# Text tiles with the head pair innermost, queries loaded by batch, and a new order of the Sync queue

## What was changed

Four things are changed together.

- The text tiles `ext`, `Rq`, `tprob` and `far_prob` hold the four pairs innermost (`[P, x, 4]` instead of `[P, 4, x]`). A skewed read is then one run for each partition instead of four; the engines read and write with a stride of four elements where they work along `x`.
- The queries are kept in DRAM by batch, and loaded as plain rows into a new tile `q_rows`, two loads a batch instead of four. ScalarE copies them into the diagonal blocks at p = 4 and 5; for the first two batches VectorE does it in the stage before.
- In the Sync queue, a skewed store is issued first in its row, and the skewed load of the same half between the row's two transposes. Before, a store came at the end of a row and its load at the end of the next.
- A small one: `top_ready` is dropped, and `maxes_ready` counts four a row.

```diff
-    qT = [m.sb(f"qT_{s}", [P, PAIRS, T], F16) for s in "hl"]
+    qT = [m.sb(f"qT_{s}", [P, B, PAIRS, NQ], F16) for s in "hl"]
...
-            sp.dma_start(scr["q"][s], qT[s][:, :, :].rearrange("p m t -> p (m t)")).then_inc(q_stored, 16)
+            sp.dma_start(scr["q"][s].rearrange("b p f -> p b f"), qT[s][:, :, :, :].rearrange("p b m q -> p b (m q)")).then_inc(q_stored, 16)
...
+        self.rows = m.sb("q_rows", [P, 2, 2, PAIRS, NQ], F16)
...
     def load(self, sp, b):
         for s in range(2):
-            for e in range(2):
-                h = slice(e * HD, (e + 1) * HD)
-                src = self.q[s].rearrange("p (m t) -> p m t", m=PAIRS)[h, :, b * NQ:(b + 1) * NQ]
-                sp.dma_start(self.tiles[b % 2][s][h, :, h], src).then_inc(self.loaded, 16)
+            sp.dma_start(self.rows[:, b % 2, s, :, :].rearrange("p m q -> p (m q)"), self.q[s, b]).then_inc(self.loaded, 16)
+
+    def block(self, b, s, e):
+        h = slice(e * HD, (e + 1) * HD)
+        return self.tiles[b % 2][s][h, :, h], self.rows[h, b % 2, s, :, :]
...
         work.vector(dve)
+        dve.wait_ge(queries.zeroed, 4)
+        dve.wait_ge(queries.loaded, 64)
+        for b in range(2):
+            for s in range(2):
+                for e in range(2):
+                    dst, src = queries.block(b, s, e)
+                    dve.tensor_copy(dst, src).then_inc(queries.ready, 1)
...
-    ext = [m.sb(f"rel_ext{i}", [P, 4, EXT]) for i in range(2)]
-    Rq = [m.sb(f"rel_q{i}", [P, 4, TXT]) for i in range(2)]
-    tprob = [m.sb(f"tprob{i}", [P, 4, KV]) for i in range(2)]
-    far_prob = m.sb("far_prob", [P, 4, 2, TXT])
+    ext = [m.sb(f"rel_ext{i}", [P, EXT, 4]) for i in range(2)]
+    Rq = [m.sb(f"rel_q{i}", [P, TXT, 4]) for i in range(2)]
+    tprob = [m.sb(f"tprob{i}", [P, KV, 4]) for i in range(2)]
+    far_prob = m.sb("far_prob", [P, 2, TXT, 4])
...
+    QUERIES_AT = (4, 5)
+    SKEW_SCORES_AT, SKEW_PROBS_AT = (1, 2), (5, 6)
...
             for e in range(2):
-                skewed = bass.AP(tensor=rows.tensor, offset=rows.offset + e * NQ * 4 * PAD + 1,
-                                 ap=[[4 * PAD + 1, NQ], [PAD, 4], [1, NREL - 2]])
-                sp.dma_start(tprob[half][e * NQ:(e + 1) * NQ, :, TI + 1:KV - 1], skewed).then_inc(pb_loaded[half], 16)
+                skewed = bass.AP(tensor=rows.tensor, offset=rows.offset + e * NQ * 4 * PAD + 4,
+                                 ap=[[4 * PAD + 4, NQ], [1, 4 * (NREL - 2)]])
+                sp.dma_start(tprob[half][e * NQ:(e + 1) * NQ, TI + 1:KV - 1, :].rearrange("q x m -> q (x m)"),
+                             skewed).then_inc(pb_loaded[half], 16)
...
             for p in range(PAIRS):
                 r = b * 8 + p
+                if p in SKEW_SCORES_AT:
+                    store_scores(b, SKEW_SCORES_AT.index(p))
+                if p in SKEW_PROBS_AT:
+                    store_probs(b, SKEW_PROBS_AT.index(p))
                 if r + 2 < LAST:
-                    turn_prob(r + 2)
+                    turn_high(r + 2)
+                if p in SKEW_SCORES_AT:
+                    load_scores(b, SKEW_SCORES_AT.index(p))
+                if p in SKEW_PROBS_AT:
+                    load_probs(b, SKEW_PROBS_AT.index(p))
+                if r + 2 < LAST:
+                    turn_low(r + 2)
                 for j in pieces_at(r)[2]:
                     turn_ctx(b + 1, j)
-                if p == 0:
-                    store_scores(b, 0)
-                elif p == 1:
-                    load_scores(b, 0)
-                    store_scores(b, 1)
+                if p == 1 and b:
+                    sp.wait_ge(td_ready, 2 * b)
+                    load_v(vt_at, vi_at)
...
-                elif p == 4:
-                    store_probs(b, 0)
-                elif p == 5:
-                    load_probs(b, 0)
-                    store_probs(b, 1)
-                    if left > 1:
-                        sp.wait_ge(csplit_lo, prepared)
-                        context.load(sp, nat_at, nat_tail_at)
-                elif p == 6:
-                    load_probs(b, 1)
+                if p == 5 and left > 1:
+                    sp.wait_ge(csplit_lo, prepared)
+                    context.load(sp, nat_at, nat_tail_at)
...
             for q in range(4):
-                mm = pe.transpose(M1[0:KV, q * P:(q + 1) * P], tprob[half][:, q, :], ident[:, :])
+                mm = pe.transpose(M1[0:KV, q * P:(q + 1) * P], tprob[half][:, :, q], ident[:, :])
...
+                if p in QUERIES_AT and left > 1:
+                    half = QUERIES_AT.index(p)
+                    act.wait_ge(ta_ready, 2 * b + 2)
+                    act.wait_ge(queries.loaded, (b + 3) * 32)
+                    for e in range(2):
+                        dst, src = queries.block(b + 2, half, e)
+                        act.activation(dst, src, ACT.Copy).then_inc(queries.ready, 1)
```

More of the change, by code:

```diff
@@ L314, in _ @@
                 job = Q + 2 * pair + n
-                hi(job + 1, qT[0][:, pair, n * 512:(n + 1) * 512], bank[:, job % 8, :], SCALE * SA / (SA * SW))
+                hi(job + 1, qT[0][:, n * (B // 2):(n + 1) * (B // 2), pair, :], bank[:, job % 8, :].rearrange("p (b q) -> p b q", q=NQ),
+                   SCALE * SA / (SA * SW))
         weight(4)
@@ L355, in _ @@
                     job = Q + 2 * u + n
-                    dst = [q[:, bass.ds(i * 4 + u, 1), n * 512:(n + 1) * 512] for q in qT]
-                    lo(i * 8 + (job + 1), dst[1], bank[:, job % 8, :].unsqueeze(1), dst[0], SCALE * SA / (SA * SW))
+                    dst = [q[:, n * (B // 2):(n + 1) * (B // 2), i * 4 + u, :] for q in qT]
+                    lo(i * 8 + (job + 1), dst[1], bank[:, job % 8, :].rearrange("p (b q) -> p b q", q=NQ), dst[0], SCALE * SA / (SA * SW))
         for i in range(0, PAIRS):
@@ L470, in __init__ @@
         self.tiles = [[m.sb(f"q_diag_{n}{i}", [P, PAIRS, P], F16) for n in "hl"] for i in range(2)]
+        self.rows = m.sb("q_rows", [P, 2, 2, PAIRS, NQ], F16)
         self.q = q
         self.zeroed = m.sem("q_diag_zeroed")
-        self.loaded = m.sem("q_diag_loaded")
+        self.loaded = m.sem("q_rows_loaded")
+        self.ready = m.sem("q_diag_ready")
     def zero(self, pool):
@@ L512, in _ @@
         first_load(sp)
-        sp.wait_ge(queries.zeroed, 4)
         for b in range(2):
@@ L612, in cross_attention @@
     maxes_ready = m.sem("maxes_ready")
-    top_ready = m.sem("top_ready")
     negmax_ready = m.sem("negmax_ready")
@@ L683, in store_scores @@
             sp.wait_ge(ext_ready, 2 * (2 * b + half + 1))
-            sp.dma_start(scr["skew_r"][b, half], ext[half][:, :, :].rearrange("q m x -> q (m x)")).then_inc(ext_stored, 16)
+            sp.dma_start(scr["skew_r"][b, half], ext[half][:, :, :].rearrange("q x m -> q (x m)")).then_inc(ext_stored, 16)
         def load_scores(b, half):
@@ L690, in load_scores @@
             for e in range(2):
-                skewed = bass.AP(tensor=rows.tensor, offset=rows.offset + e * NQ * 4 * EXT + NQ - 1,
-                                 ap=[[4 * EXT - 1, NQ], [EXT, 4], [1, TXT]])
-                sp.dma_start(Rq[half][e * NQ:(e + 1) * NQ, :, :], skewed).then_inc(r_loaded[half], 16)
+                skewed = bass.AP(tensor=rows.tensor, offset=rows.offset + e * NQ * 4 * EXT + 4 * (NQ - 1),
+                                 ap=[[4 * EXT - 4, NQ], [1, 4 * TXT]])
+                sp.dma_start(Rq[half][e * NQ:(e + 1) * NQ, :, :].rearrange("q x m -> q (x m)"), skewed).then_inc(r_loaded[half], 16)
         def store_probs(b, half):
             sp.wait_ge(tp_ready, 2 * (2 * b + half + 1))
-            sp.dma_start(scr["skew_p"][(b % 2) * 2 + half].rearrange("q (m x) -> q m x", m=4)[:, :, MAXREL:MAXREL + TXT],
-                         tprob[half][:, :, 0:TXT]).then_inc(p_stored, 16)
+            sp.dma_start(scr["skew_p"][(b % 2) * 2 + half][:, 4 * MAXREL:4 * (MAXREL + TXT)],
+                         tprob[half][:, 0:TXT, :].rearrange("q x m -> q (x m)")).then_inc(p_stored, 16)
         def load_probs(b, half):
@@ L705, in load_probs, with turn_high @@
             for e in range(2):
-                skewed = bass.AP(tensor=rows.tensor, offset=rows.offset + e * NQ * 4 * PAD + 1,
-                                 ap=[[4 * PAD + 1, NQ], [PAD, 4], [1, NREL - 2]])
-                sp.dma_start(tprob[half][e * NQ:(e + 1) * NQ, :, TI + 1:KV - 1], skewed).then_inc(pb_loaded[half], 16)
-        def turn_prob(r):
+                skewed = bass.AP(tensor=rows.tensor, offset=rows.offset + e * NQ * 4 * PAD + 4,
+                                 ap=[[4 * PAD + 4, NQ], [1, 4 * (NREL - 2)]])
+                sp.dma_start(tprob[half][e * NQ:(e + 1) * NQ, TI + 1:KV - 1, :].rearrange("q x m -> q (x m)"),
+                             skewed).then_inc(pb_loaded[half], 16)
+        def turn_high(r):
             if r == 0:
@@ L717, in turn_prob, with turn_low @@
             sp.dma_start_transpose(PT[r % 2][0][:, :, :], prob_s[r % 2][0][:, :]).then_inc(pt_loaded[r % 2], 16)
```

(96 more changed lines are left out.)

## The program it belongs to

```python
q = _heads(x @ Wq)                       # 16 heads of 64
# text: 77 rows
sim = jnp.einsum('bihd,bjhd->bhij', q, k) * SCALE
dist = jnp.clip(jnp.arange(TEXT)[None, :] - jnp.arange(nq)[:, None], -MAXREL, MAXREL) + MAXREL
sim = sim + jnp.einsum('bihd,ijd->bhij', q, rel_k[dist]) * SCALE
attn = jax.nn.softmax(sim, axis=-1)
out = jnp.einsum('bhij,bjhd->bihd', attn, v)
out = out + jnp.einsum('bhij,ijd->bihd', attn, rel_v[dist])
# image: 16 rows, audio: the other 1508 rows
out = out + stream(Wk_ip, Wv_ip, ctx_i) * (jnp.tanh(alpha) + 1.0)
out = out + stream(Wk_ap, Wv_ap, ctx_a) * (jnp.tanh(beta) + 1.0)
return out.reshape(b, nq, INNER) @ Wo + bo
```

## Where the time went without the edit

| | |
|---|---|
| time, median of 3 runs | 1770.03 us (1767.89 to 1772.36) |
| time of the profiled execution | 1761.19 us |
| its span | 1759.4 us |
| granted TensorE clock, mean | 0.959 |
| TensorE matmul busy | 1597.7 us (91%) |
| VectorE busy | 1020.5 us (58%) |
| ScalarE busy | 777.8 us (44%) |
| GpSimd busy | 688.2 us (39%) |
| DMA packets, bytes | 631322, 229.23 MB |
| of these under 512 B | 594643 |

### Its profile

The page is one execution under the profiler, slowest core; times in us unless marked ns, Lnnn a source line. Parts: engine busy times, 40 slices in busy tenths (PEclk is TensorE's granted clock), DMA queues, the critical chain, the costliest instruction groups (busy, mean ns, idle before and its releaser), DMA issues. The chain is left out here.

```text
span 1759.4 us, 32892 instructions
## 1 busy us (share of the span) xinstructions
PE 1597.7 (91%) x13085; PEld 1117.4 (64%) x13085; DVE 1020.5 (58%) x2370; ACT 777.8 (44%) x1322; POOL 688.2 (39%) x613
## 2 busy tenths in 40 slices
PE   6955999999999999999999999999999758899997
PEld 3623667777677777777677676767777544554543
DVE  5543556565655656565555655555565456855886
ACT  6533544445444444444444444444544223344332
POOL 2121445353444535354444535345453325400232
PEclk9986999999999999999999999999999978987999
DMA  6775778787888878888787989688886410010110
GB/s 178 212 261 141 137 145 161 152 175 138 165 145 151 163 142 179 132 167 144 140 157 140 159 149 182 123 157 153 148 158 120 76 38 13 16 59 18 55 37 24
DMA packets 631322, 229.23 MB, mean 130 GB/s; under 512 B 594643, under 2 KB 617375, under 8 KB 628865
## 3 DMA queue, kind: packets, MB, share of 16 engines
q1 hardware_dynamic: 631169, 227.12, 64.5%
HBM read 68.63 MB, written 32.58 MB: 58 GB/s over the span
## 5 line engine op out<-in xcount | busy, mean ns | idle before, releaser
L799 POOL TENSOR_TENSOR prob_l<-prob,prob_h 128x768 f16<-128x768 f32 (+1 forms) x256 | 408.8, 1619 | 658.6 <-ACT prob_h L1026 658.6
L52 PE MATMUL U_bank<-ctx_h,probT_h 128*128 128x256 f16 (+1 forms) x1536 | 419.5, 273 | 0.0
L54 PE MATMUL U_bank<-ctx_h,probT_l 128*128 128x256 f16 (+1 forms) x1536 | 419.0, 273 | 0.0
L53 PE MATMUL U_bank<-ctx_l,probT_h 128*128 128x256 f16 (+1 forms) x1536 | 419.0, 273 | 0.0
L1088 DVE TENSOR_REDUCE maxes<-S 128x1 f32<-128x512 f32 (+1 forms) x384 | 261.7, 682 | 212.3 <-PE S L54 212.0
L52 PE MATMUL S<-ctxT_h,q_fold_h 128*128 128x512 f16 (+2 forms) x1024 | 325.2, 327 | 27.7 <-ACT prob L1018 12.8
L53 PE MATMUL S<-ctxT_l,q_fold_h 128*128 128x512 f16 (+2 forms) x1024 | 334.6, 327 | 0.0
L1018 ACT ACTIVATE prob<-S,negmax 128x1508 f32<-128x1508 f32 x128 | 193.8, 1514 | 317.9 <-DVE negmax L1093 317.9
L54 PE MATMUL S<-ctxT_h,q_fold_l 128*128 128x512 f16 (+2 forms) x1024 | 315.0, 326 | 0.0
L1026 ACT ACTIVATE prob_h<-prob 128x768 f16<-128x768 f32 (+1 forms) x256 | 198.4, 828 | 0.3
L54 PEld LDWEIGHTS U_bank<-ctx_h,probT_l 128*128 128x128 f16 (+1 forms) x1536 | 150.3, 98 | 17.8
(11 more groups left out here) (353 smaller groups left out, 3058.2 us busy)
## 6 DMA issues: line engine op xcount, KB each, us to landing
ctx_nat<-in_ctx SPq DMA_DIRECT2D x16, 1408.0 KB
skew_score_scratch<-rel_ext SPq DMA_DIRECT2D x32, 280.0 KB, 2.7
expert_f<-in_w SPq DMA_DIRECT2D x24, 256.0 KB, 3.6
kt_scratch<-KT SPq DMA_DIRECT2D x4, 1488.0 KB, 12.0
KT_b<-kt_scratch SPq DMA_DIRECT2D x16, 372.0 KB, 3.7
v_scratch<-v_out SPq DMA_DIRECT2D x11, 512.0 KB, 4.4
V_b<-v_scratch SPq DMA_DIRECT2D x16, 308.0 KB
rel_q<-skew_score_scratch SPq DMA_DIRECT2D x64, 77.0 KB, 2.5
```

The costliest lines, as they stand in the source:

```text
L52: pe.matmul(out, lh, rh, start=first, stop=False)
L53: pe.matmul(out, lh, rl, start=False, stop=False)
L54: return pe.matmul(out, ll, rh, start=False, stop=last)
L799: pool.tensor_tensor(lo[:, c], prob[:, c], hi[:, c], ALU.subtract).then_inc(psplit_lo, 1)
```

## Expected

The prediction took TensorE to bound the cross attention, the stage changed. From 1770 us it took 19 us for the earlier skewed load and 1 us for freer queues, and added 4 us at the start: 1754 us, range 1740 to 1776.

## Measured

The edit saved 3.4% of the run time.

The kernel after takes 1706.7 us (median of 4 runs, 1702.2 to 1713.6) where the kernel before takes 1769.4 us: a ratio of 0.9657, with a 95% interval of 0.9618 to 0.9696. In a later comparison, where the kernel before takes 1755.7 us, it takes 1706.55 us, 0.9701 (0.9664 to 0.9738). The profiled execution took 1705.0 us, its span is 1703.3 us.

The account below looks back on a forecast made before the run.

Parts of the forecast that it names:

- What bounds the stage: Cross attention: TensorE bounds it, waiting about 35 us in all before the transposes of the text probabilities.
- How much of them goes: 19 us, at 1.2 us a batch: Second half's skewed load, Sync queue: issued ahead of the second transpose, it saves 1.2 us in each of 16 batches.
- the sum: Whole kernel: 1770 - 19 - 1 + 4 = 1754 us.
- Longer runs and fewer query pieces: 1 us: Skewed transfers and query loads: they free the queues a little, 1 us gained, mostly before the attention.
- ScalarE's copies cost nothing: Cross attention: four added copies a batch, at most 0.77 us each, 3.1 us a batch, cost nothing on the path.
- 4 us more at the start: Start: VectorE's eight copies and the query store in smaller pieces add perhaps 4 us once.
- The slower case: Second half's store lands late behind the context load: 1.5 us more waiting in 14 batches, 4 us at start, 1795 us.
- The milder one: Text probability transposes: a milder way to a slower kernel, TensorE reading strided probabilities at half speed; no time given.

## Afterwards

### Why the prediction was wrong

It had the sign right and forecast 1754 us, range 1740 to 1776; measured were 1706.7 us. The main cause of the outcome is the one it named, and it was sized too small: TensorE, the engine that bounds the cross attention, waited 32.3 us for skewed loads (the read of the text probabilities back from DRAM, once for each half of a batch) before it could transpose the text probabilities, and waits 2.1 us now. That these waits carry the time is shown by moving only the large context load behind the second half's skewed load in the kernel before: 32.3 us of waits became 6.6 us, and the time fell by 36 us, from 1755.3 to 1719.2 us.

- **What bounds the stage.** The prediction said TensorE, with about 35 us of waits before the text transposes. Right: the trace had 32.3 us. But it put them all on the second half's load; 9.0 us stood before the first half's transposes, and these went too.
- **How much of them goes: 19 us, at 1.2 us a batch.** This is the step that failed: 30.2 us went, and mostly not for the reason given. The prediction let the second half's load come 1.2 us earlier, behind a context load that stays in its place. Counted from the context load it hardly moved: 8.1 us behind it, 8.5 us before (medians of 12 batches). The context load itself is issued 14.5 us after VectorE has normalised row p = 4, and 17.0 us before, because the queue ahead of it had moved up: the first half's skewed load is issued at 11.2 instead of 14.7 us, and the second half's store now lies behind the context load. So the second half's load comes at 22.9 instead of 25.8 us. The new order alone moved it by only 0.6 us and left 18.0 of the 23.3 us of the second half's waits; it took 8.4 of the first half's 9.0 us. In time, the new order alone gives 25 us, the new layout alone 18.5 us, the new queries alone 4 us, the whole beside the same kernel before 49 us.
- **Waits left out.** 14.6 us of TensorE's waits before the first score matmul of a row aren't in the sum. GpSimd waited 32.3 us for the skewed scores, ScalarE for GpSimd, and TensorE for ScalarE. With the order changed alone, GpSimd's wait is gone and these 14.6 us are too, though 11.2 us of waits for late transposes by DMA came in their place; with only the context load moved, 28.6 and 10.6 us of them stay. The chain between them is read from the waits.
- **The clock left out.** A wait can cost more than its length. In six places of the traced run TensorE was on the 1.2 GHz level for some microseconds behind such waits, 10.2 us of full clock in all; in the traced run after the change none of this is in the stretch, in a second trace 1.7 us. The sum counted waiting time alone.
- **Longer runs and fewer query pieces: 1 us.** Far too small, and the layout, which shares this 1 us with the queries, is worth 18.5 us alone: 631322 DMA packets became 594458, the store of the probabilities lands in 2.1 us and not 2.9, and the waits before the transposes fall from 32.3 to 12.2 us. The queries are worth 4 us alone, not clear of the measurement, but 14 us once the new order is in (1730.9 to 1716.5 us, two sessions whose kernels before differ by 0.3 us). With the new order the queue stands still for each store, and 11.2 us of waits for late transposes had come, of which 3.9 us are left with the shorter query loads.
- **ScalarE's copies cost nothing.** The prediction allowed 0.77 us for each of them; they take 0.62 us, and no wait of TensorE names them. Right, as far as the traces show.
- **4 us more at the start.** Not seen. VectorE's eight copies take 0.29 us each, 2.3 us together, and TensorE does wait for the last of them. But in the same stage the four query loads are issued in 1.89 us; the eight of before held the queue from 118.34 to 130.16 us. Counted from the issue of the load of `beta`, a little ahead of the query loads, the first matmul of the cross attention comes 16.1 to 17.0 us later in the five traces with the new queries, and 18.4 to 18.8 us later in the five with the old ones: some 2 us less. What the stages ahead of that cost isn't settled. This first matmul starts at 130.9 us in the traced run and at 135.1 us before, but kernels with the old queries start it anywhere from 130.9 to 135.1 us.
- **The slower case, in which the second half's load is issued later than before and the queue stands still for its store.** Half of it came: the queue stood still for stores of the probabilities for 39.4 us in all, but the load was issued 2.9 us earlier and not later. With the order changed alone, standing still did cost: it is there that the 11.2 us of waits for late transposes came. In the whole change 0.9 us of them are left.
- **The milder one, TensorE reading the strided probabilities at half speed in the transposes.** Partly there: the weight load of a transpose went from 140 to 207 ns, and the matmul from 273 to 283 ns. VectorE's reductions of 308 columns went from 468 to 720 ns, ScalarE's write of 372 columns from 477 to 890 ns. On the path this shows as 5.1 us, TensorE's waits for VectorE's `u_sb`, 1.2 to 6.3 us; they are 5.9 us or more in each of the five traces with the new layout, and 1.6 us or less in each with the old. The Trainium skill ("SBUF — State Buffer", section "Door 1: The DMA port swizzle") gives SBUF cache lines of 16 bytes, with a penalty for each access that goes to a new one. Four float32 of stride are just that, and the slowed operations of VectorE, ScalarE and TensorE agree. GpSimd's operations run along the new inner axis, and its subtraction over 308 columns stayed at 0.70 us.

What stays open: some 5 us of busy time, whether the context load held the skewed load up by its place in the queue or by filling the DMA engines, and how the layout's gain divides between the skewed stores, the skewed loads and the packets that are gone.

### What to carry to other kernels

A queue that issues everything in program order is a timeline of its own: when a late transfer holds up the bounding engine, work out when the whole queue reaches it, not only what was moved just before it. Look for the large prefetch ahead of a small load that someone waits for; here, putting 1.4 MB behind it was one move and gave 36 us, nearly three quarters of what the whole rewrite gave. And when you price a wait of the matmul engine, allow for the clock that may be lost behind it: 10.2 us beside 32.3 us of these waits in the kernel before, though nothing beside the 18.6 us of them that stay with the new order alone.

### What the runs showed of the hardware that was not expected

- A stride of four float32 costs differently by engine: VectorE's reduction 1.54 times (468 to 720 ns), ScalarE's write from PSUM 1.87 times (477 to 890 ns), TensorE's weight load 1.48 times (140 to 207 ns). ScalarE's exponential over the same tile as one contiguous run stayed at 0.51 us.
- A wait of 3.38 us left the clock at full speed, and one of 2.08 us was followed by a window of 4 us at 0.60. The length of a wait alone doesn't tell whether the clock falls.
- The kernel before took 1769.4 us in the first comparison and 1755.3 to 1756.0 us in three later ones on three chips; the kernel after took 1706.7 and 1706.6 us. One reading is that time with many near misses on waits varies more between chips than time without; these runs don't show that.
